# A graph network's first block on one core: the rows of the edge placing as steps made by ScalarE, GpSimd's early work moved

## The edit

The rows of the edge placing: ScalarE makes the sign of (column - row - 0.5) for each of the 160 groups (`row_step`, minus one to one side of the row and plus one to the other) in the place of GpSimd's one-hot. The accumulated product holds steps; behind the loop ScalarE copies them to SBUF, one matmul with a matrix of plus and minus a half (`unstep`) turns them into rows, and VectorE copies those into `es`. ScalarE's other work of this part (conditioning, ReLU of x, first layer norm) is woven into the same loop, in the order of the groups. GpSimd keeps the powers.

The conditioning: the hidden layer of 16 x 1250 is laid out in three pieces of 418 columns at partitions 0, 32 and 64; its weights are loaded three times, after GpSimd has set the constants, and ahead of x.

GpSimd's work for block 1: the second matrices and the addition of the output bias to x wait for the masks of the first scores; the addition goes tile by tile. The count over the rows of `ct` (`per_in`) moves from the turning of the counts to the up projection of the first block.

```diff
-LOW_AT, HIDDEN_AT, SILU_AT = 14, 10, 25
+MATRICES_AT, LOW_AT, HIDDEN_AT, SILU_AT = 8, 12, 8, 22
...
-        z = hidT[0:COND, 0, :]
-        zexp = hidT[0:COND, 1, :]
-        silu = hidT[0:COND, 2, :]
+        z = hidT[0:96, 0, 0:418]
+        zexp = hidT[0:96, 1, 0:418]
+        silu = hidT[0:96, 2, 0:418]
...
-        row_hot = sa("row_hot", [P, 4, 128], F16)
+        row_step = sa("row_step", [P, 4, 128], F16)
+        unstep = sa("unstep", [128, 128], F32)
+        steps = sa("steps", [128, 2 * SLOTS], F32)
...
+        fw1 = sa("fw1", [2 * FREQS, 96], F32)
+        gcmp = run[:].rearrange("p r n -> p (r n)").bitcast(F32)[:, 0:(GROUPS + 1) * BUCKETS].rearrange("p (g b) -> p g b", b=BUCKETS)
...
-        junk = pacc[:].bitcast(F16)[:, 0:N]
...
+        junk = shift[:].bitcast(F16)[:, 0:N]
...
-            for dst_, name in ((fw1, "L0_gnn_f_w1"), (fw2, "fw2_stack"), (fb1, "f_b1"), (fb2, "fb2_stack")):
-                sp.dma_start(dst_[:], a[name]).then_inc(pre_in, 16)
+            sp.wait_ge(consts_set, 1)
+            for k in range(3):
+                for dst_, name in ((fw1[:, 32 * k:32 * k + COND], "L0_gnn_f_w1"), (fw2[32 * k:32 * k + COND, :], "fw2_stack"),
+                                   (fb1[32 * k:32 * k + COND, :], "f_b1")):
+                    sp.dma_start(dst_, a[name]).then_inc(pre_in, 16)
+            sp.dma_start(fb2[:], a["fb2_stack"]).then_inc(pre_in, 16)
             sp.dma_start(x[:], a["x"].rearrange("(t p) d -> p t d", p=P)).then_inc(pre_in, 16)
...
+            for base_, value in ((0, 0.5), (1, -0.5), (-127, 0.5)):
+                nc.gpsimd.affine_select(out=unstep[:], in_=unstep[:], compare_op=ALU.not_equal, fill=value, base=base_,
+                                        pattern=[[-1, 128]], channel_multiplier=1)
+                nc.gpsimd.drain()
             drained_inc(consts_set)
...
-            for c in range(EC):
-                if c >= 4:
-                    pool.wait_ge(edge_placed, c - 3)
-                nc.gpsimd.tensor_scalar(row_hot[:, c % 4, :], col_iota[0:P, 0:128], slot_row[:, c:c + 1], None,
-                                        ALU.is_equal).then_inc(row_hot_ready, 1)
-                if c == POWERS_AT:
-                    pool.wait_ge(var_ready, 1)
-                    nc.gpsimd.tensor_tensor(rstd[:], var[:], mhalf[:], ALU.pow).then_inc(rstd_ready, 1)
-                    nc.gpsimd.drain()
-                t = (c - NORM_AT - 3) // NORM_EVERY
-                if (c - NORM_AT - 3) % NORM_EVERY == 0 and 0 <= t < T:
-                    tile_power(t)
+            pool.wait_ge(var_ready, 1)
+            nc.gpsimd.tensor_tensor(rstd[:], var[:], mhalf[:], ALU.pow).then_inc(rstd_ready, 1)
+            nc.gpsimd.drain()
+            for t in range(T):
+                tile_power(t)
             nc.gpsimd.drain()
...
+                        if i == 0:
+                            pool.wait_ge(mneg_ready, 1)
                         stack_matrices(1, at(i, 32, 32))
...
+                    if i:
+                        nc.gpsimd.tensor_tensor(x[:], x[:], brow[:, 1:2, :].to_broadcast([P, T, D]),
+                                                ALU.add).then_inc(xbias_done, 1)
+                    else:
+                        for t in range(T):
+                            pool.wait_ge(mneg_ready, t + 1)
+                            last = nc.gpsimd.tensor_tensor(x[:, t, :], x[:, t, :], brow[:, 1, :], ALU.add)
+                        last.then_inc(xbias_done, 1)
...
-            V.tensor_scalar(slot_row[:], ib[:], 1.0, None, ALU.add)
+            V.tensor_scalar(slot_row[:], ib[:], -1.0, -0.5, ALU.mult, ALU.add)
...
-                dve.wait_ge(pre_in, 80)
+                dve.wait_ge(pre_in, 176)
...
-            dve.wait_ge(edge_placed, EC)
-            V.tensor_copy(es[:].rearrange("p a s -> p (a s)"), o_ps[:, 0:2 * SLOTS])
             V.memset(two_rows[:].bitcast(F32), 0.0)
             V.memset(ident_r[:].bitcast(F32), 0.0)
             V.drain()
@@ -962,6 +975,9 @@
             V.memset(two_rows[0:1, :].bitcast(F32), 1.0)
             V.memset(two_rows[32:33, :].bitcast(F32), 1.0)
             V.drain().then_inc(blk_done, 1)
+            dve.wait_ge(steps_taken, 1)
+            V.tensor_copy(es[:].rearrange("p a s -> p (a s)"), o_ps[:, 512:512 + 2 * SLOTS])
+            V.drain()
...
-                    if i == 0 and t in TAKE_AT:
-                        low_part(1, TAKE_AT.index(t))
+                    if i == 0 and t - 1 in TAKE_AT:
+                        low_part(1, TAKE_AT.index(t - 1))
...
                 if i == 0:
-                    dve.wait_ge(edges_counted, 2)
                     V.tensor_tensor(per_out, per_out, edges_out[:, :, 1], ALU.add)
+                    V.drain()
+                    V.reciprocal(per_out, per_out)
+                if i == 1:
+                    dve.wait_ge(edges_counted, T)
                     V.tensor_scalar(per_in[:], per_in[:], 1.0, None, ALU.max)
                     V.drain()
-                    V.reciprocal(per_out, per_out)
                     V.reciprocal(per_in[:], per_in[:])
...
-            act.wait_ge(stage_in, 16)
-            A.activation(cw[:, 0:2, :], stage, ACT.Copy).then_inc(cw_hi, 1)
-            for (c0, nn), job in zip(COLS, hj):
-                act.wait_ge(lin_full, job.full)
-                A.activation(z[:, c0:c0 + nn], lin_ps(job, COND, nn), ACT.Identity, bias=fb1[:]).then_inc(lin_empty[job.slot], 1)
-            A.drain()
-            A.activation(zexp, z, ACT.Exp, scale=-1.0).then_inc(zexp_ready, 1)
-            act.wait_ge(norm_ready, 1)
-            for t in range(T):
-                if t in (2, 5, 8):
-                    (c0, nn), job = COLS[t // 3], cj[t // 3]
+            for c in range(EC):
+                if c == 0:
+                    act.wait_ge(payload_ready, 1)
+                if c >= 4:
+                    act.wait_ge(edge_placed, c - 3)
+                A.activation(row_step[:, c % 4, :], col_iota[0:P, 0:128], ACT.Sign, bias=slot_row[:, c:c + 1]).then_inc(row_step_ready, 1)
+                if c == MATRICES_AT:
+                    act.wait_ge(stage_in, 16)
+                    A.activation(cw[:, 0:2, :], stage, ACT.Copy).then_inc(cw_hi, 1)
+                if c == HIDDEN_AT + 1:
+                    for k, job in enumerate(hj):
+                        rows = slice(32 * k, 32 * k + 32)
+                        act.wait_ge(lin_full, job.full)
+                        A.activation(z[rows, :], lin_ps(job, 96, 418)[rows, :], ACT.Identity, bias=fb1[rows, :]).then_inc(lin_empty[job.slot], 1)
+                    A.drain()
+                    A.activation(zexp, z, ACT.Exp, scale=-1.0).then_inc(zexp_ready, 1)
+                t, rest = divmod(c - SHIFTS_AT - 1, 2)
+                if rest == 0 and 0 <= t < T:
+                    if t == 0:
+                        act.wait_ge(norm_ready, 1)
+                    A.activation(x[:, t, :], x[:, t, :], ACT.Relu, bias=nmr[:, t:t + 1], scale=rstd[:, t:t + 1]).then_inc(x0_ready, 1)
+                if c - 2 in COND_AT:
+                    (c0, nn), job = COLS[COND_AT.index(c - 2)], cj[COND_AT.index(c - 2)]
                     act.wait_ge(lin_full, job.full)
                     A.activation(condS[:, c0:c0 + nn], lin_ps(job, 128, nn), ACT.Identity, bias=fb2[:]).then_inc(cond_hi, 1)
-                A.activation(x[:, t, :], x[:, t, :], ACT.Relu, bias=nmr[:, t:t + 1], scale=rstd[:, t:t + 1]).then_inc(x0_ready, 1)
-
...
-            norm(0)
+                n, rest = divmod(c - NORM_AT - 1, NORM_EVERY)
+                if rest == 0 and 1 <= n <= T:
+                    scaled(0, n - 1)
+                if rest == 0 and 3 <= n < T + 3:
+                    turned(0, n - 3)
+            act.wait_ge(edge_placed, EC)
+            A.activation(steps[:], o_ps[:, 0:2 * SLOTS], ACT.Copy).then_inc(steps_copied, 1)
...
                     for t in range(T):
                         copy_turned(t)
-                        A.activation(junk, ct[:, t, :], ACT.Copy, accum_out=per_in[:, t:t + 1])
-                        A.drain()
-                        if t in TAKE_AT:
-                            high_part(1, TAKE_AT.index(t))
-                    A.drain().then_inc(edges_counted, 2)
+                        if t - 1 in TAKE_AT:
+                            high_part(1, TAKE_AT.index(t - 1))
...
+                    if i == 0 and n < T:
+                        A.activation(junk, ct[:, n, :], ACT.Copy, accum_out=per_in[:, n:n + 1])
+                        A.drain().then_inc(edges_counted, 1)
...
             for c in range(EC):
-                pe.wait_ge(row_hot_ready, c + 1)
+                pe.wait_ge(row_step_ready, c + 1)
                 pe.wait_ge(slot_hot_ready, c + 1)
-                mm(o_ps[:, 0:2 * SLOTS], row_hot[:, c % 4, :], slot_hot[:, c % 4, :, :].rearrange("p a s -> p (a s)"),
+                mm(o_ps[:, 0:2 * SLOTS], row_step[:, c % 4, :], slot_hot[:, c % 4, :, :].rearrange("p a s -> p (a s)"),
```

(59 more changed lines are left out.)

## The computation

```python
ph = noise_levels * freqs
emb = jnp.concatenate([jnp.sin(ph), jnp.cos(ph)], axis=-1)
cond = jax.nn.silu(emb @ f_w1 + f_b1) @ f_w2 + f_b2       # 16 wide
# in each block
xn = (x - mu) * jax.lax.rsqrt(var + EPS)
y = xn * (1.0 + (cond @ sw + sb)) + (cond @ bw + bb)
scores = jnp.einsum('ehd,ehd->eh', q[src], k[dst])        # softmax over the edges of one src
```

## Where the time went without the edit

| | us |
|---|---|
| median of 3 runs (3078.52 to 3081.78) | 3078.63 |
| the profiled execution | 3081.62 |
| its span | 3079.9 |
| TensorE busy | 2855.9 (93%) |
| VectorE busy | 2052.6 (67%) |
| ScalarE busy | 866.2 (28%) |
| GpSimd busy | 714.1 (23%) |

### Its profile

The page is one execution under the profiler, slowest core; times in us unless marked ns, Lnnn a source line. Parts: engine busy times, 40 slices in busy tenths (PEclk is TensorE's granted clock), DMA queues, the critical chain, the costliest instruction groups (busy, mean ns, idle before and its releaser), DMA issues.

```text
span 3079.9 us, 31253 instructions
## 1 busy us (share of the span) xinstructions
PE 2855.9 (93%) x11230; PEld 1816.5 (59%) x11230; DVE 2052.6 (67%) x3758; ACT 866.2 (28%) x1154; POOL 714.1 (23%) x639
## 2 busy tenths in 40 slices
PE   2869979999999999999999999999999999999999
PEld 0336646676556666555667555667645566556555
DVE  8889946776757776766777674778686876623211
ACT  2218842222212222221222321222322213213221
POOL 3760003333023334031334120334320000000000
PEclk9989989999999999999999999999999999999999
DMA  4000020000400000320000230000145244421001
GB/s 106 1 1 1 1 89 7 1 28 14 126 35 14 1 28 14 97 64 14 1 28 1 66 109 14 1 15 14 47 127 166 65 128 142 130 80 40 14 1 34
DMA packets 74678, 143.61 MB, mean 47 GB/s; under 512 B 11428, under 2 KB 11819, under 8 KB 74524
## 3 DMA queue, kind: packets, MB, share of 16 engines
q1 hardware_dynamic: 68988, 129.58, 13.7%
q0 software_dynamic: 5536, 12.03, 1.2%
HBM read 130.66 MB, written 10.92 MB: 46 GB/s over the span
## 4 chain that ended last, share of the span: by engine, by line
PE 73%; DVE 17%; issue 4%; ACT 3%; DMA 1%; DVEq 1%; POOL 1%; ACTq 0%; SPq 0%
PE ps L1636 13%; PE ps L1859 11%; PE ps L1888 10%; PE ps L1730 6%; PE ps L1833 4%; PE ps L1545 4%; PE ps L1608 4%; DVE prob L1069 4%; DVE x L1059 3%; PE ps L1562 2%; PE ps L1880 2%; PE ps L1719 2%; DVE ps L1014 2%; PE ps L1704 2%; PE ps L1721 2%
## 5 line engine op out<-in xcount | busy, mean ns | idle before, releaser
L706 POOL TENSOR_TENSOR pacc<-pacc,prob 125x628 f32<-125x628 f32 (+1 forms) x288 | 404.7, 1405 | 350.6 <-DVE prob L1088 350.6
L1636 PE MATMUL ps<-yT,w 128*128 128x416 f32 (+1 forms) x1152 | 442.2, 541 | 15.2 <-DVE qk_lo L1005 5.9
L1730 PE MATMUL ps<-prob,big 125*128 125x314 f32 x1280 | 394.8, 431 | 14.0 <-DVE prob L1088 10.9
L1417 ACT ACTIVATE prob<-prob 125x628 f32<-125x628 f32 x320 | 233.0, 728 | 574.7 <-DVE prob L1069 574.7
L1888 PE MATMUL ps<-pieces,counts_r 125*125 125x512 f32 x1400 | 353.3, 406 | 0.0
L1636 PEld LDWEIGHTS ps<-yT,w 128*128 128x128 f32 x1152 | 229.3, 201 | 202.8 <-issue 188.9
L1088 DVE SCALAR_TENSOR_TENSOR prob<-prob,typed 125x628 f32<-125x628 f32 x320 | 260.1, 813 | 70.3 <-ACT prob L1417 68.1
L1888 PEld LDWEIGHTS ps<-pieces,counts_r 125*125 125x125 f32 x1400 | 257.2, 185 | 76.9 <-issue 17.4
L1719 PE MATMUL ps<-qk_hi 128*125 128x314 f32 x640 | 271.5, 424 | 11.2 <-DVE prob L1069 10.6
L1730 PEld LDWEIGHTS ps<-prob,big 125*128 125x128 f32 x1280 | 228.0, 190 | 81.3 <-DVE prob L1088 27.2
L1014 DVE CUSTOM_DVE_ANT_0 ps<-ps,typed 125x628 f32<-125x628 f32 x320 | 257.9, 816 | 10.0 <-PE ps L1704 9.9
(11 more groups left out here) (214 smaller groups left out, 4488.2 us busy)
## 6 DMA issues: line engine op xcount, KB each, us to landing
basis<-in_basis SPq DMA_DIRECT2D x160, 256.0 KB, 2.7
lite_ring<-in_basis SPq DMA_DIRECT2D x120, 256.0 KB, 2.6
w<-in_m_w SPq DMA_DIRECT2D x8, 1024.0 KB, 6.6
w<-in_wk SPq DMA_DIRECT2D x5, 1024.0 KB, 6.4
w<-in_wv SPq DMA_DIRECT2D x4, 1024.0 KB, 5.5
oT<-in_cw SPq DMA_DIRECT2D x8, 512.0 KB, 4.1
w<-in_wq SPq DMA_DIRECT2D x4, 1024.0 KB, 5.4
w<-in_wo SPq DMA_DIRECT2D x4, 1024.0 KB, 5.4
```

The lines of the kernel that those rows point to most:

```text
L706: nc.gpsimd.tensor_tensor(pacc[:, c0:c0 + nn], pacc[:, c0:c0 + nn], prob[:, n % 3, p0:p0 + nn], ALU.add).then_inc(psum_done, 1)
L1417: A.activation(prob[:, n % 3, :], prob[:, n % 3, :], ACT.Exp, scale=DH ** -0.5).then_inc(exp_done, 1)
L1636: last = mm(lin_ps(job, 128, nn), weight[:, k, m * 128:(m + 1) * 128], lhs[:, k, c0:c0 + nn], start=(k == 0), stop=(k == KD - 1))
L1730: last = mm(o_halves[:, b, :], vrow[:, t, h * DH:(h + 1) * DH], prob[:, n % 3, b * QUARTER:(b + 1) * QUARTER], start=(t == 0), stop=(t == ...
```

## Expected

The prediction took the first 460 us to be bound by waits on edge placing, VectorE's work behind it and the turning of the counts; 6 + 7 + 13 + 8 - 2 = 32 us off gave 3048 us, range 3034 to 3066.

## Measured

Run time went down by 1.3%.

The changed kernel takes 3038.77 us (median of 4 runs, 3036.32 to 3041.74), the kernel before 3078.57 us in the same comparison: 39.8 us less, ratio 0.987 with a 95% interval of 0.9853 to 0.9887. The profiled execution took 3037.72 us, its span is 3036.0 us.

A forecast was written before the change was run, and what follows sets the result against it.

The forecast's parts named there:

- The way behind the loop: Behind the placing loop: 8 us instead of 21, 13 us off, with GpSimd's add to x moved, matmul and copy added.
- The turning of the counts: While edge counts are turned: the count over ct leaves ScalarE's chain, 1.23 us a tile, saving 7 to 8 us.
- The pace of the loop: In the placing loop: VectorE's 2.0 us a step replaces GpSimd's 2.42; 4 us over ten steps, 2 us elsewhere.
- The conditioning: Reciprocal of the conditioning, 7.95 us on the chain, takes a third: 5.3 us go, about 1.5 from its neighbours.
- The longer setup: Against the gains: a longer setup on GpSimd and later loads cost about 2 us.
- The way to a slower kernel: In the placing: ScalarE, in order through four functions, loses 0.3 us per group, 48 us; about 3100 us, slower 0.04.

## Afterwards

### Why the prediction was right, and where it was not

The prediction of 3048 us, from a sum of 32 us in gains (3078.6 less 32 is 3046.6), was right in direction and held 3038.8 us in its range; 39.8 us were gained. The main cause is GpSimd's work for block 1 (the second matrices and the addition of the output bias to x), which ran beside VectorE's work behind the placing loop and made it wait: moving it behind the masks, alone in the kernel before, took 16.3 us off (3062.5 against 3078.8 us). Second comes an edit that the prediction never priced: ScalarE and VectorE take the parts of the next head's projection one tile later, which alone took 11.0 us off (3067.5 against 3078.4 us).

- **The way behind the loop.** The prediction put 10.2 us of VectorE's 21 us down to a cast waiting for GpSimd's addition to x, added some 2 us for a new matmul and a copy, and expected 8 us in place of 21, 13 us off. Cause and size came out: with the addition and its matrices moved alone, the cast took 0.23 instead of 10.19 us and the stage behind it began 13.7 us earlier. The whole change shows 14.0 us there. But the working does not give its 8 us: 21 less 10.2 and 2 more make about 13. What closed the gap it did not name: two small operations of VectorE, which stood beside GpSimd's subtractions for the matrices, fell from 2.33 and 2.18 us to 0.18 and 0.19, 4.1 us together, and the new matmul and copy cost nothing (7.09 us for this way with them and without them). To that extent the size was luck. The Trainium skill, in the page "SBUF — State Buffer", section "Who interferes with whom", says that `cast` and `tensor_scalar` on VectorE can enter modes that use a port pair shared with GpSimd, and that whoever issues first has the pair for its whole instruction while the other blocks. The trace agrees: the cast started 0.85 us into the addition of 10.96 us and ended 0.08 us behind it. In which mode the cast ran, no run shows.
- **The turning of the counts: the step that failed.** While TensorE turns (transposes) the edge counts tile by tile, ScalarE copies each turned tile out and also counted over the rows of `ct`. The prediction read that count, 1.23 us a tile, off ScalarE's chain and expected 7 to 8 us from moving it. The stage, from the copy of the fourth turned tile to the first sum of the attention, gave 12.1 us, for another reason. With the count put back, the changed kernel lost 3.1 us, within the scatter of the runs; with the parts put back to their old step, it lost 12.5 us and the stage was about as slow as before (31.6 against 32.2 us from the fourth to the tenth copy), although the count was gone. The count did stand on the chain before, but in a loop through two engines: TensorE's product for a part, ScalarE's taking of that part, ScalarE's copy of the next turned tile, TensorE's next turning. With the part taken one tile later the copy runs beside the product, two tiles take 6.3 instead of 10.7 us, and the count fits beside them. A piece on the chain of waits was taken for the cause, where the order of a queue had put it there. That the term looks paid in full is luck: the edit that paid it was in the same change and stood in no term.
- **The clock in that stage.** The prediction says nothing of it. Over the stretch from the fourth to the tenth copy TensorE's granted clock, as a share of the full 2.4 GHz, was 0.79 before and 0.91 after, 0.84 with the new order alone and 0.74 with the old order put back. The clock does not make the difference by itself: with GpSimd's work moved alone, which keeps the old order, it was 0.84 too, and the stretch took 31.3 us where the new order alone has 20.7. At the full clock or close to it (0.98 to 1.00) two tiles took 9.10 us in the old order with the count, 8.60 without the count, and 6.34 in the new order with it or without it; at 0.70 to 0.72 they took 11.46 in the old order. An estimate from these: at the full clock the order is worth 2.3 us in two tiles, 2.8 where the count stands there too, so over three such pairs it makes 7 to 8 of the 11.5 us that the new order alone took off the stretch; that the rest is the clock's is likely but not shown. By the same estimate the count, at 0.5 us in two tiles, was worth some 1.5 us in the old order, not 7 to 8.
- **The pace of the loop.** Expected 6 us, found 4.3 us in the trace; with the rows back on GpSimd the kernel lost 4.3 us too. VectorE sets the pace now, as forecast, but the step of the first layer norm fell by 0.28 us (8.14 to 7.86), not by 0.4: in the place of GpSimd's four rows, 2.42 us, the chain has eight `slot_hot`, from 116.94 to 119.06 us, 2.12 us where 2.0 was forecast, and 0.14 us before TensorE goes on. So the rows on ScalarE, which name the change, are about a tenth of the gain.
- **The conditioning.** Expected 6.8 us, found 6.6 us up to the first statistics of the layer norm, 5.2 of it in the reciprocal (7.95 to 2.76 us). No run isolates it, but with the rows back on GpSimd and all else of the change kept, these statistics began at 88.82 us, still 5.8 us earlier than before.
- **The longer setup.** Expected 2 us, found 0.3 us at the first large VectorE operation.
- **The way to a slower kernel.** It supposed that ScalarE loses 0.3 us in each of the 160 groups by working in order through several functions. From 36 to 188 us the trace has one load of a function table, 1.28 us, and a row takes 0.39 us on ScalarE; the steps of the loop got shorter, not longer, so this did not come.
- **What stays open.** 36.7 us lie ahead of the attention in the two traces. The traces are 43.9 us apart, and the other 7.2 us can't be placed: from one attention block to the next it is 486.8, 481.9 and 480.8 us in the trace of before and 481.6, 480.4 and 481.9 us in that of after, on the same work, so 5 us in one block are within the scatter, and the runs of the kernel before are spread over 8 us (3074.9 to 3083.2).

The parts nearly add up when they are measured one by one: 16.3 us for GpSimd's work and 11.0 for the order, each alone in the kernel before, 4.3 us lost when the rows were undone in the changed one, and some 6 us of conditioning from the trace, 38 against 39.8 us. The 3.1 us of the count are within the scatter and left out.

### What to carry to other kernels

Before a piece on the chain of waits is moved away, follow the loop that it stands in: an engine that works in order may hold back a short copy behind a wait for a long product, and taking that wait one step later can be worth more than removing the piece. A simple VectorE operation that takes many times its usual time is to be looked at beside GpSimd's timeline, since its wait is booked as busy time. Work on GpSimd that nobody waits for still has to be put where VectorE does not run such operations; to start it earlier, inside the placing loop, only moved the loss (13.5 us there, 13.7 behind the loop).

### What the runs showed of the hardware that was not expected

Between GpSimd's additions VectorE got no more than one waiting operation through: beside ten additions of 1.23 us one after the other, one `slot_hot` went through per addition, 1.22 us apart instead of 0.25. With one addition of 10.96 us a single cast waited for 10.19 us. Split into tiles or in one piece, GpSimd's work for block 1, some 19 us of it, cost VectorE's chain about the same, 13.5 and 13.7 us.
